# Graph attention on one core: adjacency transfers of 128 KB to 128 partitions instead of 256 KB to 32

**Trace summary.** How to read it: one execution, slowest core, us unless ns; L and a number is a source line. 1 busy time by engine, 2 the same in 40 slices (tenths; PEclk the granted TensorE clock), 3 DMA queues, 4 the chain that set the end, 5 groups by cost and what they waited for, 6 DMA issues and landing times.

```text
span 355.9 us, 6906 instructions
## 1 busy us (share of the span) xinstructions
PE 275.4 (77%) x2230; PEld 228.2 (64%) x2230; DVE 282.2 (79%) x613; ACT 226.3 (64%) x227; POOL 56.9 (16%) x67
## 2 busy tenths in 40 slices
PE   0816956857999979597968795879785978699992
PEld 0804833645877868486857684768564867578881
DVE  3678769999999897679867985799479867889924
ACT  3064868976769676677677767776666757745301
POOL 0053009967000100002000200020002000200202
PEclk9975998898999999989999999999999999989998
DMA  7899799999829999998999989998999799600001
GB/s 202 239 248 250 196 250 250 239 253 245 208 58 244 242 219 253 247 250 218 230 248 249 237 218 244 243 244 204 241 239 240 196 244 245 150 7 1 16 14 31
DMA packets 26142, 71.60 MB, mean 201 GB/s; under 512 B 4496, under 2 KB 8720, under 8 KB 26128
## 3 DMA queue, kind: packets, MB, share of 16 engines
q1 hardware_dynamic: 26128, 71.46, 82.8%
HBM read 69.34 MB, written 2.10 MB: 201 GB/s over the span
## 4 chain that ended last, share of the span: by engine, by line
DMA 19%; PE 18%; SPq 15%; DVE 10%; issue 9%; ACT 4%; POOL 1%; ACTq 0%; POOLq 0%; DVEq 0%
DMA raw<-in_adj 19%; SPq L232 11%; PE ps L911 9%; PE ps L913 9%; SPq L250 4%; ACT lo_mask L327 3%; DVE lo_mask L579 2%; DVE attn L667 2%; DVE hi_mask L582 1%; DVE lo_mask L571 1%; ACT adj L366 1%; DVE tot L660 1%; POOL res L822 1%; DVE AT L453 1%; DVE acc L684 0%
## 5 line engine op out<-in xcount | busy, mean ns | idle before, releaser
L911 PE MATMUL ps<-BD,hi_mask 128*128 128x258 f16 x1024 | 238.3, 278 | 48.2 <-DVE hi_mask L582 44.2
L913 PE MATMUL ps<-BD,lo_mask 128*128 128x258 f16 x1024 | 238.3, 279 | 0.0
L911 PEld LDWEIGHTS ps<-BD,hi_mask 128*128 128x128 fp8e4 x1024 | 102.4, 100 | 71.9 <-issue 56.1
L366 ACT ACTIVATE adj<-raw 128x2048 fp8e4<-128x2048 int32 x56 | 106.6, 1906 | 56.0 <-DMA raw<-in_adj 56.0
L913 PEld LDWEIGHTS ps<-BD,lo_mask 128*128 128x128 fp8e4 x1024 | 101.7, 99 | 16.5
L571 DVE TENSOR_SCALAR lo_mask<-s_bc,nt_col 128x512 uint8<-128x512 f32 (+1 forms) x160 | 83.5, 587 | 0.0
L327 ACT ACTIVATE lo_mask<-s_bc,H 128x512 int8 (+1 forms) x96 | 76.8, 855 | 9.8 <-PE ps L913 9.8
L453 DVE STREAM_TRANSPOSE AT<-adj 128x256 uint32<-128x256 uint32 x128 | 48.8, 419 | 28.3 <-ACT adj L366 28.0
L822 POOL TENSOR_TENSOR res<-attn,x_sb 128x128 f32<-128x128 f32 x32 | 17.4, 569 | 245.5 <-DVE attn L667 231.6
L579 DVE SCALAR_TENSOR_TENSOR lo_mask<-AT,lo_mask 128x512 uint32<-128x512 uint32 x64 | 45.0, 704 | 10.6 <-ACT lo_mask L327 9.4
L582 DVE SCALAR_TENSOR_TENSOR hi_mask<-AT,lo_mask 128x512 uint32<-128x512 uint32 x64 | 47.9, 749 | 2.2
(11 more groups left out here) (94 smaller groups left out, 115.3 us busy)
## 6 DMA issues: line engine op xcount, KB each, us to landing
raw<-in_adj SPq DMA_DIRECT2D x256, 256.0 KB, 10.2
x_sb<-in_x SPq DMA_DIRECT2D x16, 128.0 KB, 2.8
out<-res SPq DMA_DIRECT2D x32, 64.0 KB
small<-in_weights SPq DMA_DIRECT2D x1, 132.5 KB, 2.3
```

The lines of the kernel that those rows point to most:

```text
L366: nc.scalar.activation(adj8[:, r % RING, :], raw[:, r % RING].rearrange("p s j -> p (s j)"), ACT.Sign, saturate=False).then_inc(raw_conver ...
L911: T.matmul(ps[:, g, 0:2 * PAD], his[:, k, P * g:P * g + P], tables[:, K * c + k, 0], start=first, stop=final)
L913: last = T.matmul(ps[:, 4 + g, 0:2 * PAD], los[:, k, P * g:P * g + P], tables[:, K * c + k, 1], start=first, stop=final)
```

**Timings so far.**

- time, median of 3 runs: 356.42 us (351.26 to 358.0)
- profiled execution, its own time: 357.77 us
- its span in the profile: 355.9 us
- busy share PE / DVE / ACT / POOL: 77% / 79% / 64% / 16%
- moved by DMA: 71.6 MB, mean 201 GB/s over the span
- adjacency transfers: 256 of 256 KB, median 10.2 us from issue to landing
- ScalarE waits for the adjacency (from 107 to 307 us): 54.9 us

**Computes.**

```python
h = jnp.maximum(_layernorm(x, axis=-1), 0.0)
H = h @ W_w.T + W_b
e = (H @ a_src)[:, None] + (H @ a_dst)[None, :] + a_b
e = jnp.where(adj == 0, -jnp.inf, e)
e = jnp.where(e >= 0, e, 0.2 * e)
out = x + jax.nn.softmax(e, axis=1) @ H
```

**Change tried.** A half becomes eight transfers of 128 KB. Each takes 32 of the half's rows; its destination is all 128 partitions, with 1 KB per partition. The partition is (g, e): g is one of 16 column pieces of 256 columns (1 KB), outermost, and e one of 8 rows. The free dimension then holds the other parts of the row number. Each block transpose works on words of 4 columns as before, but the words of a row group now lie differently, so each half needs four transposes of 128 words per partition instead of two of 256, and they write runs of 8 words instead of 32. The layout of `AT` after them is the same. The count that a semaphore of a full buffer reaches goes from 64 to 128.

```diff
-    FILL = 16 * Q
+    FILL = 128
...
-    adj_q = adj.rearrange("(h i c a k) (q j) -> c k h q a i j", h=2, i=2, c=C, a=B, k=K, q=Q)
+    adj_q = adj.rearrange("(s c d e k) (g j) -> c k s d g e j", s=Q, c=C, d=K, e=8, k=K, g=16)
...
             def load(h, c, k, pair):
 
-                for q in QUADRANTS:
-                    sp.dma_start(raw[B * q:B * q + B, h % RING], adj_q[c, k, pair, q]).then_inc(raw_in[h % RING], 16)
+                for i in range(2):
+                    for d in range(K):
+                        sp.dma_start(raw[:, h % RING, i, 256 * d:256 * d + 256],
+                                     adj_q[c, k, 2 * pair + i, d]).then_inc(raw_in[h % RING], 16)
...
-            at_v = AT[:].rearrange("p x c (k q a) -> p x k q c a", k=K, q=Q)
+            at_v = AT[:].rearrange("p x (g m) (k q d e) -> p x k q m d g e", m=2, k=K, q=Q, d=K)
 
             def turn(parity, r):
 
                 for i in range(2):
-                    last = V.transpose(at_v[:, parity, r // 2, 2 * (r % 2) + i],
-                                       adj8[:, r % RING, 1024 * i:1024 * i + 1024].bitcast(u32)
-                                       .rearrange("p (c b) -> p c b", c=C))
+                    for m in range(2):
+                        last = V.transpose(at_v[:, parity, r // 2, 2 * (r % 2) + i, m],
+                                           adj8[:, r % RING, 1024 * i:1024 * i + 1024].bitcast(u32)
+                                           .rearrange("p (d m g e) -> p m d g e", d=K, m=2, g=K)[:, m])
                 last.then_inc(halves_turned, 1)
```

**Forecast.** Adjacency transfers were taken to bound the kernel, with SyncE's issues becoming the limit just under the old block. From 356.4 us, minus 8 us in the loop, plus 3 us in the opening, gave about 352 us, range 338 to 392.

**Outcome.** Slower: a run takes 22.3% more time than it did.

The changed kernel takes 432.3 us (median of 4 runs, 432.2 to 434.0), the kernel before 356.5 us in the same comparison. The ratio is 1.223, with a 95% interval of 1.207 to 1.239: slower by 76 us. The ratio is taken over fast runs alone, and of the four of the kernel before only two, 351.3 and 356.4 us, count as such; the two medians divide to 1.213.

The account below looks back on a forecast made before the run.

Parts of the forecast that it names:

- That the DMA engines bound the kernel before, and that VectorE and TensorE had slack: From 107 to 307 us: DMA engines all but full at about 237 GB/s, VectorE 28.7 and TensorE 29.3 us of 36 to 37.
- That transfers to all 128 partitions let the DMA engines go faster: Adjacency loads: spread over 128 partitions instead of 32, expected above 237 GB/s; faster transfers save at most about 4 us a block.
- If a transfer of 128 packets costs SyncE no more, a block needs 64 x 0.50 = 32.0 us: SyncE in the loop: loads at an unchanged 0.50 us each, plus 2.9 us for four stores, make a 35 us block.
- The gain of 1.5 us a block: Loop: SyncE's 35 us limit lies just under the old block, saving 1.5 us in each of about 5.5 blocks, 8 us.
- a loss of 3 us: Opening of the kernel: the added VectorE transpose time costs perhaps 3 us there.
- The small transposes, put at 3 us of the kernel: VectorE: 0.27 us each against 0.41, adding 2 us a block, off the path when load-bound, perhaps 3 us in the opening.
- The strongest rival, an issue as dear as a store's 0.545 us: SyncE in the loop: a block takes 49.5 us, the kernel ends near 400 us; no separate chance given.
- the prediction's own 5.5 blocks: Loop: about 5.5 blocks, the count by which the 1.5 us gain per block was multiplied to 8 us.
- "Slower by over 2%": Whole kernel: outcome class given chance 0.37, against 0.35 for faster by over 2% and 0.28 for within 2%.
- the cheap issue: SyncE's loads in the loop: an issue of 128 packets costs no more than before, one load every 0.50 us.
- Its reason, that the issue is dearer for its 128 packets: SyncE's loads: 128 packets make an issue dearer, like a store's 0.545 us, which has 128 packets too.

**Why the prediction was wrong.**

The forecast was 352 us, in a range of 338 to 392; measured were 432.3 us. The main cause is the time that SyncE needs to issue the loads: 0.54 us for an instruction of the new transfers instead of 0.32 us, eight to a half (1 MB of the adjacency) instead of four. In the loop the 64 loads of a block (eight halves) take 46.9 us of SyncE, four stores 3.1 us, and about 1 us passes between the groups, so no block can be faster than 51 us, where it took 36 to 37. With the packets, their size, the partitions and the number of issues of the change kept, and only the source given one stride (it then reads other elements of the adjacency, in the same amount), an issue took 0.33 us and the kernel 348.7 us.

- **That the DMA engines bound the kernel before, and that VectorE and TensorE had slack:** right. The DMA engines were 97 to 100% busy in the loop, and SyncE waited 79.3 us for buffers. With the same 1 KB packets as the change in half as many issues, a block took 33.8 us from its results to the next instead of 36.8, and the kernel 338.1 us, with VectorE doing the smaller transposes.
- **That transfers to all 128 partitions let the DMA engines go faster:** not shown. With the new packets in half the issues, the loop moved 251 to 259 GB/s with the engines full, against 229 to 239 before; but packet size and partitions both differ there. Where only these two differ, at eight issues of 128 KB a half and 0.31 to 0.33 us an issue, 32 partitions with 4 KB packets gave 237 to 243 GB/s at a share of 0.77 to 0.78, and 128 partitions with 1 KB packets 228 to 235 GB/s at 0.76 to 0.79: no difference in favour of the 128. SyncE set the pace in both, so how fast the engines would go when full is open. The change itself kept its engines at a share of 0.58.
- **"If a transfer of 128 packets costs SyncE no more, a block needs 64 x 0.50 = 32.0 us":** this is the step that failed. It was the term that set the new limit, it was taken from issues of another shape, and it measured 0.73 us instead of 0.50, 46.9 us a block instead of 32.0. The structure of the sum was right: SyncE did become the limit, and the measured block of 50.9 us is the sum of its issues and of the short gaps between them.
- **The gain of 1.5 us a block:** turned into a loss of 12.8 us in each of five blocks, 247.7 us together instead of 183.8. Another 11 us were lost ahead of them, where SyncE's issues were the limit as well: 208 loads without a wait, 0.66 us from one to the next. The gain would not have come with cheap issues either: with the source of one stride SyncE needed 37.4 us a block (33.5 for the loads, 3.0 for the stores, 1.0 between them) and not 35, and the five blocks took 183.4 us. That this kernel, at 348.7 us, came near the forecast of 352 is luck: its gain of 8 us on the kernel before lies ahead of the loop, where the sum had a loss of 3 us and where the DMA engines moved 257 GB/s instead of 241 (from 9 to 84 us).
- **The small transposes, put at 3 us of the kernel:** put too high, and harmless. A transpose takes 0.27 us as estimated, and with the transposes cut alone the kernel took 358.4 us, ratio 1.0015 (0.997 to 1.006).
- **The strongest rival, an issue as dear as a store's 0.545 us:** right in the price and in the block (49.5 us forecast, 50.9 measured), but its sum was put near 400 us, with no working given. By the prediction's own 5.5 blocks, 13 us more for each make 72 us and a kernel of 428 us, close to the 432.3 measured and outside the stated range. "Slower by over 2%" had the largest of the three chances, 0.37, yet the forecast of 352 stood on the cheap issue.
- **Its reason, that the issue is dearer for its 128 packets:** wrong. With 128 packets to 128 partitions and a source of one stride the issue took 0.33 us. With 32 packets of 4 KB to 32 partitions and a source of two strides, it took 0.56 us and the kernel 436.4 us; with one stride in the same kernel, 0.31 us and 346.1 us. With 256 packets in an issue of the change's shape it took 0.56 us, hardly more than with 128. What is dear is the shape: the source walks 16 pieces and 8 rows where the destination walks 128 partitions. The profile of before had a pointer to it: the weights, with 128 packets too and the same size on both sides, took 0.403 us to issue, and the stores, 4 x 32 rows against 128 partitions, 0.545.

Why such a source costs 0.22 us more is not shown by these runs, nor whether it's the unequal outermost sizes or the two strides that don't merge with the destination. The old loads also had two strides on the source side (32 rows, 2 groups) at 0.32 us, but 32 was the outermost size on both sides, which points to the first.

**What to carry to other kernels.**

Before a transfer is cut into more and other pieces, multiply the issues by the issue time of a transfer of the same shape, both sides written out dimension by dimension, and hold the product against the stage; here 64 x 0.73 us against 36 us. Do it for the cheap case too: 64 x 0.52 us and the stores already filled the 36 to 37 us of a block. If the queue's track is solid and the time to landing is short (2.6 us here, 10.2 before), the issuing engine is the limit and not the DMA engines. The transfers to all partitions paid best with half the issues (338.1 us); with the cheap shape, cutting the transfers in two did the same for the old packets to 32 partitions (346.1 us) as for the new ones (348.7 us). The cheap loads here all had the same outermost size on both sides.

**What was unexpected of the hardware.**

- An issue's time depends on the shape and hardly on the packets. Least times of the adjacency loads on SyncE: 0.31 us for 32 and for 64 packets, 0.33 for 128, with the same outermost size on both sides; 0.54 for 128, 0.56 for 256 and 0.56 for 32, with unlike ones. The Trainium skill's page "Perfetto Trace Analysis", section "What 'DMA-bound' means", says of a kernel bound by the queue that issues its transfers that large descriptors are what matters; the runs here differ: 4 KB packets with the dear shape gave 436.4 us and 1 KB packets with the cheap one 348.7 us.
- Transfers from a source with 8 pieces outermost stood at about 204 GB/s at a DMA share of one half, with 8 small packets to a transfer instead of 16: it ran on half of the engines, and the kernel took 408.3 us.
- Cutting the old transfers in two made the kernel faster, 346.1 us against 357.1 (ratio 0.970), with the same packets of 4 KB and the DMA share in the loop at 0.77 to 0.78 instead of 0.97 to 1.00. From 9 to 84 us the engines moved 256 GB/s instead of 241, at a share of 0.88 instead of 0.98. Why the engines need less time for the same packets is not shown.
